# Attention stage of a transformer layer: where VectorE does the first pieces of the expert choice

## The diff under test

For every block but the last, the first two pieces of the choice of its tile 0 (`tops(0)` and `tops(8)`, eight top-8 searches each) are done at the block's own end: `tops(0)` ahead of the last normalisation, `tops(8)` between it and the addition that empties `wo0`. The next block's front skips them and begins with `pairs`. The two subtractions `oT_lo` in the front come behind `pairs` and `topis(0)`, where they came behind `tops(0)` and `pairs`; the addition that empties `wo1` comes behind piece 6 (`scale`), where it came behind piece 5 (`bests`). In the last block, which did five pieces at its end already, the normalisation comes behind the first piece, where it came behind the third.

```diff
-                WO1_AFTER = 5
+                WO1_AFTER = 6
...
                     if not first:
-                        wait_emptied(dve, i - 1, "sc3")
-                        dve.wait_ge(tab_ready, W * i)
-                        dve.memset(spare[:], 0.0)
                         for n, piece in enumerate(choose(W * i - W, 0)):
+                            if n < 2:
+                                continue
                             piece()
-                            if n == 0 or n == 2:
-                                oT_lo(ptb[:], 4 * i - 1 + n // 2, n // 2, late_lo)
+                            if n == 2 or n == 3:
+                                oT_lo(ptb[:], 4 * i - 3 + n, n - 2, late_lo)
                             if n == WO1_AFTER:
                                 dve.wait_ge(aux_full, NU * i + UI["wo1"] + 1)
                                 add_x(i, 1, bank("wo1"), False)
...
-                    if own:
-                        dve.wait_ge(tab_ready, W * i + W)
-                        dve.memset(spare[:], 0.0)
-                        own[0]()
-                        own[1]()
-                    for piece in own[2:3]:
-                        piece()
+                    dve.wait_ge(tab_ready, W * i + W)
+                    dve.memset(spare[:], 0.0)
+                    own[0]()
                     normalise(3)
-                    for piece in own[3:5]:
+                    for piece in own[1:]:
                         piece()
                     dve.wait_ge(d_xres, 16 * i + 16)
                     dve.wait_ge(aux_full, NU * i + UI["wo0"] + 1)
...
-                body(0, True, [])
+                body(0, True, choose(0, 0)[:2])
                 with dve.Fori(1, NI - 1) as i:
-                    body(i, False, [])
+                    body(i, False, choose(W * i, 0)[:2])
                 own = choose(W * (NI - 1), 0)
                 body(NI - 1, False, own[:5])
```

## What the kernel has to compute

```python
xn = _layernorm(x)
# attention branch, by windows of 128 tokens
sim = einsum('bwhid,bwhjd->bwhij', q, k) * scale      # 128 queries x (16 + 128) keys
out = einsum('bwhij,bwhjd->bwhid', softmax(mask(sim)), v) ... @ w_out
# expert branch
s1, i1 = top_k(sim1, 8)          # of 64 keys, for each of 8 heads
s2, i2 = top_k(sim2, 8)
all_sc = s1[..., :, None] + s2[..., None, :]          # 64 sums for each head
fs, pk = top_k(all_sc, 8)
fi = take_along_axis(all_idx, pk)
hidden = gelu(xn . expert_down[fi]) * relu(fs)
ffn = hidden . expert_up[fi]
x = x + attention(xn) + ffn
```

## Baseline

| | before |
|---|---|
| median of 3 runs | 1825.97 us (1825.71 to 1826.01) |
| profiled execution, its own time | 1825.9 us |
| its span | 1824.1 us |
| mean granted clock of TensorE | 0.98 |
| TensorE busy | 1683.6 us (92%) |
| VectorE busy | 1543.7 us (85%) |
| ScalarE busy | 837.2 us (46%) |
| GpSimd busy | 128.3 us (7%) |

### Its profile

How to read it: one execution, slowest core, us unless ns; L and a number is a source line. 1 busy time by engine, 2 the same in 40 slices (tenths; PEclk the granted TensorE clock), 3 DMA queues, 4 the chain that set the end, 5 groups by cost and what they waited for, 6 DMA issues and landing times. The chain is left out here.

```text
span 1824.1 us, 45887 instructions
## 1 busy us (share of the span) xinstructions
PE 1683.6 (92%) x16962; PEld 1406.6 (77%) x16962; DVE 1543.7 (85%) x4710; ACT 837.2 (46%) x2030; POOL 128.3 (7%) x240
## 2 busy tenths in 40 slices
PE   6999999999999999999947599999999999999999
PEld 5667777677776677776736588898888888898888
DVE  5598888988888988888986788888898888888895
ACT  2655545555455545455516244444444334444442
POOL 1000001100011100011009000000000000000000
PEclk9999999999999999999968699999999999999999
DMA  5011110001110011100500000000000000000000
GB/s 189 12 32 39 39 37 30 19 31 39 37 39 25 18 37 39 37 30 19 217 22 16 7 17 24 8 19 22 22 22 22 22 16 22 10 18 22 22 22 12
DMA packets 47253, 60.41 MB, mean 33 GB/s; under 512 B 5744, under 2 KB 38512, under 8 KB 46704
## 3 DMA queue, kind: packets, MB, share of 16 engines
q1 hardware_dynamic: 47216, 59.92, 10.1%
HBM read 43.98 MB, written 15.93 MB: 33 GB/s over the span
## 5 line engine op out<-in xcount | busy, mean ns | idle before, releaser
L297 PE MATMUL ups<-upw_h,tok_l 128*128 128x256 f16 x1024 | 280.1, 273 | 29.8 <-DVE tok_l L1493 29.8
L1361 ACT ACTIVATE tok_h<-early 128x512 f16<-128x512 f32 x256 | 161.2, 630 | 315.3 <-DVE early L1485 315.3
L298 PE MATMUL ups<-upw_l,tok_h 128*128 128x256 f16 x1024 | 279.8, 273 | 0.0
L299 PE MATMUL ups<-upw_h,tok_h 128*128 128x256 f16 x1024 | 279.7, 273 | 0.0
L298 PE MATMUL dps<-zb,wd_h 128*128 128x256 f16 x1024 | 279.1, 273 | 0.0
L297 PE MATMUL dps<-zb,wd_l 128*128 128x256 f16 x1024 | 279.1, 273 | 0.0
L299 PE MATMUL dps<-zb,wd_h 128*128 128x256 f16 x1024 | 279.1, 273 | 0.0
L1485 DVE SCALAR_TENSOR_TENSOR early<-cps,g_s,early 128x512 f32<-128x512 f32 x256 | 191.1, 747 | 91.7 <-ACT early L1350 49.0
L1350 ACT ACTIVATE early<-dps,undo_d 128x512 f32<-128x512 f32 x256 | 176.0, 687 | 179.7 <-PE dps L299 178.4
L519 ACT ACTIVATE prob<-sim,negmax 128x144 f32<-128x144 f32 x512 | 188.4, 387 | 121.4 <-DVE negmax L805 121.4
L1493 DVE TENSOR_TENSOR tok_l<-early,tok_h 128x512 f16<-128x512 f32 x256 | 174.6, 682 | 1.6
(11 more groups left out here) (215 smaller groups left out, 3792.4 us busy)
## 6 DMA issues: line engine op xcount, KB each, us to landing
xin<-in_L_attn_x SPq DMA_DIRECT2D x17, 256.0 KB, 3.4
z_scratch<-zhl SPq DMA_DIRECT2D x16, 256.0 KB, 2.0
share<-in_L_ffn_expert_down SPq DMA_DIRECT2D x16, 256.0 KB, 2.6
share<-in_L_ffn_expert_up SPq DMA_DIRECT2D x16, 256.0 KB, 2.8
xres<-in_L_attn_x SPq DMA_DIRECT2D x16, 256.0 KB, 2.7
out<-y SPq DMA_DIRECT2D x32, 128.0 KB, 1.7
early<-in_L_ffn_expert_down SPq DMA_DIRECT2D x1, 4096.0 KB, 12.9
rows<-in_L_ffn_expert_up SPq DMA_DIRECT2D x1, 4096.0 KB, 22.3
```

Of the source, the lines that this page charges most:

```text
L297: pe.matmul(outp, wl, xh, start=first, stop=False)
L298: pe.matmul(outp, wh, xl, start=False, stop=False)
L299: return pe.matmul(outp, wh, xh, start=False, stop=last)
L1361: act.activation(tok_piece(tok_h, n), tok_piece(g, n), ACT.Copy).then_inc(tok_hi, 1)
```

## Timing with the edit

Change in run time: -0.9%.

The changed kernel takes 1810.37 us (median of 4 runs, 1809.44 to 1810.88), the kernel before 1825.89 us in the same comparison (1825.71 to 1826.01): 15.5 us less, a ratio of 0.991 with a 95% interval of 0.9897 to 0.9922. The profiled execution took 1810.6 us, its span is 1808.9 us. Work is the same; VectorE's busy time even rose by 3.6 us, from 1543.7 to 1547.3 us.

The account below looks back on a forecast made before the run. TensorE was taken to limit the border, running almost without a gap, and VectorE the middle of a block. About 0.65 us gained per border, over 15 borders, gave about 10 us: 1816 us, range 1809 to 1822.5 us.

Parts of the forecast that it names:

- The pieces nearly free at the block's end: Block's end: two pieces, 2.24 us in all, fit VectorE's idle gaps of 1.01 and 2.1 us, becoming nearly free.
- At most 1.4 us of the lead usable at the first maximum: Next block's front: first scores end at 385.20, VectorE takes their maximum at 386.62, so at most 1.4 us counts.
- TensorE's wait of 0.54 us ahead of its second transposes and about 0.1 us more, 0.65 us for a border: Before pm0: TensorE's 0.54 us wait for the first probabilities goes, with about 0.1 us more; a border gains about 0.65 us.
- The rest of VectorE's lead ends as a longer wait for `pm0`: At the first memory transpose: VectorE already waits 0.74 us for pm0; the rest of its lead lengthens that wait.
- The strongest way to slower: Addition emptying wo1, behind scale, holds TensorE at qk5 0.5 us per block: 1833 us; slower by over 0.2% given 0.05.

Follow-up runs that it names:

- more lead: Changed kernel with the second tile 0 lookup's comparison and product done for 64 values instead of 512: 1809.59 us, ratio 0.9904 to the kernel before.

## Looking back

### Why the prediction was right in kind and short in size

The forecast was a gain of about 10 us, to 1816 us; measured were 15.5 us, to 1810.37 us.

**Main cause.** VectorE's first maximum of a block releases the exponentials on ScalarE, they release TensorE's transposes, and TensorE's first transpose for the memory keys, `pm0`, releases VectorE again. The change brings that maximum 1.37 us forward (17.28 us behind the store of tile 0 that ends the block before, instead of 18.65), and TensorE hands over `pm0` 1.10 us earlier (23.93 instead of 25.03 us). A block becomes 1.12 us shorter, and 15 borders give 16.8 us, of which 15.5 us appear in the medians. That the lead is the cause, and not better use of VectorE, was shown by three kernels. With the pieces still at the block's end but the front in its old order the kernel took 1826.18 us: no gain, the first maximum at 18.65 us. With only the addition for `wo1` back in its old place it took 1823.93 us: the lead was 0.21 us, and a block 0.21 us shorter (55.10 instead of 55.31 us). With 0.92 us of VectorE's work taken out of each front of the changed kernel besides, it took 1809.59 us, and a block took 54.19 us, where it took 54.21 us with the change alone.

**The pieces nearly free at the block's end: right.** From VectorE's last copy of a transpose for the memory keys (`pmT_l`) to the addition for `wo0` it was 4.17 us before and is 4.17 us.

**At most 1.4 us of the lead usable at the first maximum, because the first scores are ready no earlier: right.** With 0.92 us less work in the front VectorE waited 0.87 us for the scores and the maximum stayed at 17.28 us. Of the 2.24 us that left the front, 0.73 us went into a longer wait for ScalarE's copy `oT_h` (0.93 instead of 0.20 us), which the prediction put at nothing. That this cost no time is luck: 1.51 us were left of the lead, and the 1.37 us that reached the maximum are just what the scores allow. The new order is what let the rest through: with `topis(0)`, the first eight index searches, behind that wait, as in the old order, the maximum came no earlier.

**TensorE's wait of 0.54 us ahead of its second transposes and about 0.1 us more, 0.65 us for a border: too small, the term was 1.1 us.** Its mechanism was the right one, as the vanished wait for `probT` shows, but it was read from the idle time that the waits and the timeline give ahead of an instruction, and on TensorE that undercounts. A group of matmuls is shown busy until its modelled end, while the next group, where nothing holds it, starts before that end. The three transposes of the table are shown for 0.55 us; with no wait behind them the next transposes start 440.41 - 440.03 = 0.38 us after their start. Before, they started 391.69 - 390.61 = 1.08 us after. The wait was therefore 1.08 - 0.38 = 0.70 us where the idle time said 0.54. In the same way the first transposes came 0.31 us earlier (20.80 instead of 21.11 us), where a gap of 0.14 us was to be seen (the matmul before them was shown until 388.56 + 0.38 = 388.94, and they started at 389.08). Together that is 1.0 us, by starts, instead of 0.68 us; the other 0.1 us of the 1.10 lies in the stretches between, and what made them shorter stays open. The Trainium skill has both halves of this: "Perfetto Trace Analysis", section "Tensor Engine Instruction (MATMUL, LD_WEIGHTS)", says that the end of a matmul in the trace is estimated, and "TensorE: Matmul & The Clock Gate", section "Step-by-step: what each phase is for", that the drain of one matmul overlaps the fill of the next. This trace agrees with the overlap: 0.55 us shown, 0.38 us from start to start.

**The rest of VectorE's lead ends as a longer wait for `pm0`: wrong.** That wait became shorter, 0.47 instead of 0.70 us in the blocks shown. VectorE lost 0.28 us of its lead to the second scores and more on the way: it came to `pm0` 0.87 us earlier than before, and TensorE handed it over 1.10 us earlier. Nor does the wait of 0.70 us say that a lead of VectorE is lost there: in the kernel with a lead of 0.21 us it stayed at 0.70 us while the block became 0.21 us shorter.

**The strongest way to slower, the later addition for `wo1` holding TensorE at the projection `qk5`: did not happen.** Counted from the store the addition stands at 8.58 us, where it stood at 8.82 us before, so it came earlier and not later. In its old place, one piece earlier, it made VectorE wait 1.23 us, and the kernel so built was only 1826.62 - 1823.93 = 2.7 us faster than the one before.

### What to carry to other kernels

In this kernel, filled idle time of an engine was worth nothing until the lead reached the place where another engine waits. Follow the moved work to that place, and look for the waits in between that swallow it (here one for `oT_h`, with which the whole gain was gone when the front kept its old order, and one for a bank, with which only 2.7 us were left). Size a wait of TensorE by the distance between starts, against the same two instructions where nothing holds them, and not by the idle time beside the second. A wait that stays the same while the time falls belongs to a relay between engines: here 0.54 us of TensorE and 0.70 us of VectorE stayed as they were while a block became 0.21 us shorter, so such a wait doesn't say that an earlier start of either engine is worth nothing. Whether work can be put into such a wait was not tested.

### What the runs showed of the hardware that was not expected

Ahead of the first block the same code took 1.2 us longer in the profiled execution of the changed kernel. The first projections began at 34.63 us before and at 34.70 us after, behind 4.84 and 4.83 us of idle time, and went at one matmul in 0.21 us at first, then at one in 0.11 us. Rows of TensorE around that step, first of the kernel before and then of the changed one:

```profile
37.57 0.42 PE L299 MATMUL aux<-zhl,wqkv_h 128*128 128x256 f16 x1
37.78 0.34 PE L297 MATMUL aux<-zhl,wqkv_l 128*128 128x256 f16 x1
37.96 0.27 PE L298 MATMUL aux<-zhl,wqkv_h 128*128 128x256 f16 x1
38.07 0.27 PE L299 MATMUL aux<-zhl,wqkv_h 128*128 128x256 f16 x1
```

```profile
39.77 0.42 PE L297 MATMUL aux<-zhl,wqkv_l 128*128 128x256 f16 x1
39.98 0.35 PE L298 MATMUL aux<-zhl,wqkv_h 128*128 128x256 f16 x1
40.17 0.27 PE L299 MATMUL aux<-zhl,wqkv_h 128*128 128x256 f16 x1
```

The step came 2.2 us later, and ten more matmuls at 0.21 instead of 0.11 us are about 1.0 us of the 1.2. The column of the granted clock says 1.00 (2.4 GHz) for this stretch in both, so it doesn't show the step. In the traces of the kernels with the old order, with the early addition for `wo1` and with more lead the step stands at 37.37, 40.03 and 39.55 us; it also came as early as before in a kernel that has the pieces at the block's end, which speaks against the change as its cause. What sets it stays open. It isn't the only thing that moves the first block: in the kernel with the old order the step came early, and yet the first store of tile 0 went out at 92.81 us, 1.43 us later than in the kernel before. Behind 3.44 us in which TensorE waited for the first probabilities, its granted clock was 0.50 from 58 to 62 us and 0.64 from 62 to 66 us there (1.00 is 2.4 GHz, 0.50 is 1.2 GHz), and 0.57 and 1.00 in the kernel before. The 19 runs of the kernel before spread over 3.1 us; how much of that comes from the first block stays open.
